# A layer norm's factor moved behind the products that follow it, in eight stages of a twelve-stage attention kernel

### What is the reference?

```python
def _layernorm(x, axis=-1, eps=1e-05):
    m = jnp.mean(x, axis=axis, keepdims=True)
    v = jnp.var(x, axis=axis, keepdims=True)
    return (x - m) / jnp.sqrt(v + eps)
...
x = x + part(_layernorm(x), ...)   # twelve parts in turn
```

### What was edited?

In eight stages XN = X - mean is written right behind the variance, and the transposes start from it. The power and the refinement run meanwhile; their result, the factor, is written to both halves of a 128-row column. Each of these stages multiplies it into the rows of its first products where they leave PSUM: on ScalarE as a copy with a scale, on VectorE as a third operand. Masked attention (layers 1 and 3), cross attention (layer 2), wide attention of layer 3, the self attention of layer 1 and three feed-forward parts (layers 0, 2 and 3) are changed. The other stages keep the norm as it was.

```diff
@@ Norm.vector
         nc.vector.tensor_scalar(M.var[:, 0:1], M.mv[:, 1:2], 1e-5, None, ALU.add).then_inc(S["ln_var"], 1)
+        if self.later:
+            nc.vector.tensor_scalar(M.XN[:, :], M.X[:, :], M.mv[:, 0:1], None, ALU.subtract).then_inc(S["ln_ready"], 1)
         dve.wait_ge(S["ln_var"], 1)
         dve.wait_ge(S["ln_root"], 1)
+        if self.later:
+            y, v, t = M.rstd[:, :], M.var[:, 0:1], M.var[:, 1:2]
+            step(nc.vector.scalar_tensor_tensor(t, y, v, y, ALU.mult, ALU.mult))
+            step(nc.vector.tensor_scalar(t, t, -0.5, 1.5, ALU.mult, ALU.add))
+            for half in range(2):
+                last = nc.vector.tensor_tensor(M.scale[half * SEQ:(half + 1) * SEQ, :], y, t, ALU.mult)
+            last.then_inc(S["ln_scale"], 1)
+            return
...
+    def factor(self, engine, rows=slice(0, SEQ)):
+        engine.wait_ge(self.S["ln_scale"], 1)
+        return self.M.scale[rows, 0:1]
@@ keep_spread (masked attention, wide attention of layer 3)
-        nc.scalar.copy(kept[:, n, :], M.bank[b]).then_inc(done, 1)
+        if factor is None:
+            nc.scalar.copy(kept[:, n, :], M.bank[b]).then_inc(done, 1)
+        else:
+            nc.scalar.mul(kept[:, n, :], M.bank[b], factor).then_inc(done, 1)
@@ cross attention
-                step(nc.vector.tensor_tensor(q[:, :], M.bank[7][0:SEQ, 0:DIM], qrow[0:SEQ, :], ALU.add))
+                step(nc.vector.scalar_tensor_tensor(q[:, :], M.bank[7][0:SEQ, 0:DIM], norm.factor(dve), qrow[0:SEQ, :], ALU.mult, ALU.add))
@@ wide attention, values
-                    nc.vector.tensor_tensor(V[:, part], M.bank[4 + n][0:SEQ, :], vbias[0:SEQ, part], ALU.add).then_inc(S["v_kept"], 1)
+                    nc.vector.scalar_tensor_tensor(V[:, part], M.bank[4 + n][0:SEQ, :], M.scale[0:SEQ, 0:1], vbias[0:SEQ, part],
+                                                   ALU.mult, ALU.add).then_inc(S["v_kept"], 1)
@@ feed-forward of layer 0
-                nc.scalar.activation(score[:, :], M.bank[4][:, 0:E], ACT.Tanh, scale=0.5).then_inc(S["sigmoids"], 1)
+                act.wait_ge(S["factors"], 1)
+                nc.scalar.activation(score[:, :], M.bank[4][:, 0:E], ACT.Tanh, scale=half_factor[:, 0:1]).then_inc(S["sigmoids"], 1)
...
-                                             scale=0.5).then_inc(S["tanhed"], 1)
+                                             scale=half_factor[:, 0:1]).then_inc(S["tanhed"], 1)
...
+                factor = norm.factor(dve, slice(0, P))
+                nc.vector.tensor_scalar(half_factor[:, :], factor, 0.5, None, ALU.mult).then_inc(S["factors"], 1)
+                dve.wait_ge(S["factors"], 1)
+                step(nc.vector.tensor_tensor(half_square[:, :], factor, half_factor[:, :], ALU.mult))
...
-                    nc.vector.scalar_tensor_tensor(x, y, 0.5, M.bank[2 + n % 2][:, 0:m], ALU.mult, ALU.mult).then_inc(S["formed"], 1)
+                    nc.vector.scalar_tensor_tensor(x, y, half_square[:, 0:1], M.bank[2 + n % 2][:, 0:m], ALU.mult, ALU.mult).then_inc(S["formed"], 1)
@@ self attention of layer 1 (q; k and vT likewise)
-                nc.scalar.copy(q[:, :], M.bank[0][:, 0:P]).then_inc(S["qk_out"], 1)
+                nc.scalar.mul(q[:, :], M.bank[0][:, 0:P], factor).then_inc(S["qk_out"], 1)
@@ feed-forward of layer 3 (logits likewise; layer 2: logits, and chosen times the factor)
-                    nc.vector.tensor_tensor(y[:, n, :], M.bank[n], brow[:, n * BANK:(n + 1) * BANK], ALU.add).then_inc(S["biased"], 1)
+                    nc.vector.scalar_tensor_tensor(y[:, n, :], M.bank[n], factor, brow[:, n * BANK:(n + 1) * BANK], ALU.mult,
+                                                   ALU.add).then_inc(S["biased"], 1)
```

More of the change, by code:

```diff
@@ L171, with __init__ @@
 class Norm:
-    NAMES = ("ln_step", "ln_var", "ln_root", "ln_ready", "ln_turned", "ln_kept")
-    def __init__(self, nc, M, S, bank):
-        self.nc, self.M, self.S = nc, M, S
+    NAMES = ("ln_step", "ln_var", "ln_root", "ln_ready", "ln_turned", "ln_kept", "ln_scale")
+    def __init__(self, nc, M, S, bank, later=False):
+        self.nc, self.M, self.S, self.later = nc, M, S, later
         self.bank = M.bank[bank]
@@ L503, in masked_attention @@
                    "fold_by_dve", "fold_by_act", "centre_step") as (block, S):
-            norm = Norm(nc, M, S, 7)
+            norm = Norm(nc, M, S, 7, later=True)
             C = Columns(nc, M, W, S, ctx, "mask", HD ** -0.5)
@@ L537, in _ @@
                 norm.keep(act)
-                keep_spread(nc, act, M, spread, S["spread"], (0, 1), S["spread_kept"])
+                keep_spread(nc, act, M, spread, S["spread"], (0, 1), S["spread_kept"], norm.factor(act, slice(0, P)))
                 nc.scalar.preload_act_table_set("natural_log_exp_and_others")
@@ L1011, in project_spread, with keep_spread @@
         last.then_inc(done, 1)
-def keep_spread(nc, act, M, kept, ready, banks, done):
+def keep_spread(nc, act, M, kept, ready, banks, done, factor=None):
     for n, b in enumerate(banks):
         act.wait_ge(ready, n + 1)
-        nc.scalar.copy(kept[:, n, :], M.bank[b]).then_inc(done, 1)
+        if factor is None:
+            nc.scalar.copy(kept[:, n, :], M.bank[b]).then_inc(done, 1)
+        else:
+            nc.scalar.mul(kept[:, n, :], M.bank[b], factor).then_inc(done, 1)
 def turn_spread(nc, pe, M, kept, ready, banks, done):
@@ L1066, in wide_attention @@
                    "o_by_act", "o_by_dve", "out_ready", "row_ready") as (block, S):
-            norm = Norm(nc, M, S, 7)
+            norm = Norm(nc, M, S, 7, later=not rotary)
             def flat(x):
@@ L1152, in _ @@
                 norm.keep(act)
-                keep_spread(nc, act, M, spread["q"], S["q_spread"], (0, 1), S["q_spread_kept"])
+                factor = None if rotary else norm.factor(act, slice(0, P))
+                keep_spread(nc, act, M, spread["q"], S["q_spread"], (0, 1), S["q_spread_kept"], factor)
                 if not rotary:
-                    keep_spread(nc, act, M, spread["k"], S["k_spread"], (2, 3), S["k_spread_kept"])
+                    keep_spread(nc, act, M, spread["k"], S["k_spread"], (2, 3), S["k_spread_kept"], factor)
                 if rotary:
@@ L1178, in _ @@
                 norm.vector(dve)
+                if not rotary:
+                    norm.factor(dve)
                 if rotary:
@@ L1270, in ffn_L0 @@
         tanh, a, aT = sb("tanh", [P, 2, WIDE]), sb("a", [P, 2, WIDE]), sb("aT", [P, 2, CH, P])
+        half_factor, half_square = sb("half_factor", [P, 1]), sb("half_square", [P, 1])
         W.fetch(number)
@@ L1286, in ffn_L0 @@
         with stage(nc, *Norm.NAMES, "logits", "sigmoids", "gated", "upped", "tanhed", "shaped", "formed", "weighed", "turned", "kept",
-                   "downed", "step", "added") as (block, S):
-            norm = Norm(nc, M, S, 7)
+                   "downed", "step", "added", "factors") as (block, S):
+            norm = Norm(nc, M, S, 7, later=True)
             @block.tensor
@@ L1566, in _ @@
                 act.wait_ge(S["product"], 1)
-                nc.scalar.copy(q[:, :], M.bank[0][:, 0:P]).then_inc(S["qk_out"], 1)
-                nc.scalar.copy(k[:, :], M.bank[1][:, 0:DIM]).then_inc(S["qk_out"], 1)
-                nc.scalar.copy(vT[:, :, :].rearrange("p d j -> p j d"),
-                               M.bank[1][:, DIM:2 * DIM].rearrange("p (j d) -> p j d", d=D)).then_inc(S["v_out"], 1)
+                factor = norm.factor(act, slice(0, P))
+                nc.scalar.mul(q[:, :], M.bank[0][:, 0:P], factor).then_inc(S["qk_out"], 1)
+                nc.scalar.mul(k[:, :], M.bank[1][:, 0:DIM], factor).then_inc(S["qk_out"], 1)
+                nc.scalar.mul(vT[:, :, :].rearrange("p d j -> p j d"),
+                              M.bank[1][:, DIM:2 * DIM].rearrange("p (j d) -> p j d", d=D), factor).then_inc(S["v_out"], 1)
                 for t in range(K.EARLY, K.BEFORE_EXP):
@@ L2097, in _ @@
                 dve.wait_ge(S["routes"], 1)
-                step(nc.vector.tensor_tensor(logits[:, :], M.bank[0][0:SEQ, 0:E], br[0:SEQ, :], ALU.add))
+                factor = norm.factor(dve)
+                step(nc.vector.scalar_tensor_tensor(logits[:, :], M.bank[0][0:SEQ, 0:E], factor, br[0:SEQ, :], ALU.mult, ALU.add))
                 step(nc.vector.tensor_reduce(red[:, 0:1], logits[:, :], AX.X, ALU.max))
@@ L2105, in _ @@
                 step(nc.vector.reciprocal(red[:, 1:2], red[:, 1:2]))
-                step(nc.vector.tensor_scalar(chosen[:, :], chosen[:, :], red[:, 1:2], None, ALU.mult))
+                step(nc.vector.tensor_scalar(chosen[:, :], chosen[:, :], red[:, 1:2], factor, ALU.mult, ALU.mult))
                 dve.wait_ge(S["product"], 1)
@@ L2163, in _ @@
                 dve.wait_ge(S["routes"], 1)
-                step(nc.vector.tensor_tensor(logits[:, :], M.bank[6][:, 0:E], br, ALU.add))
+                factor = norm.factor(dve, slice(0, P))
```

(2 more changed lines are left out.)

### What did one profiled run look like?

The page is one execution under the profiler, slowest core; times in us unless marked ns, Lnnn a source line. Parts: engine busy times, 40 slices in busy tenths (PEclk is TensorE's granted clock), DMA queues, the critical chain, the costliest instruction groups (busy, mean ns, idle before and its releaser), DMA issues. The chain is left out here.

```text
span 557.9 us, 6211 instructions; the slowest of 8 cores (551.7 to 557.9 us)
## 1 busy us (share of the span) xinstructions
PE 454.7 (81%) x2052; PEld 231.6 (42%) x2052; DVE 351.4 (63%) x680; ACT 215.5 (39%) x373; POOL 114.4 (20%) x99
## 2 busy tenths in 40 slices
PE   3999978979667876999988258986746699996975
PEld 1475422335334343445544034435522254453452
DVE  1635689985755522798877865898623259862542
ACT  0534525353120112687336335585211057751101
POOL 0001000784020000058300001082210002860000
PEclk9999989989796888999999556999556799998987
DMA  8990070000297798100053000000401740002940
GB/s 237 331 325 4 1 229 0 0 0 1 69 314 249 237 303 302 55 1 1 0 196 116 1 1 0 0 2 2 188 0 32 273 192 0 1 1 79 321 179 5
DMA packets 6223, 59.26 MB, mean 106 GB/s; under 512 B 1904, under 2 KB 2096, under 8 KB 2992
## 3 DMA queue, kind: packets, MB, share of 16 engines
q1 hardware_dynamic: 5056, 58.74, 31.0%
q10 hardware_dynamic: 1136, 0.13, 0.1%
HBM read 58.74 MB, written 0.13 MB: 106 GB/s over the span
## 5 line engine op out<-in xcount | busy, mean ns | idle before, releaser
L353 POOL TENSOR_TENSOR sums<-sums,weights 128x512 f32<-128x512 f32 (+2 forms) x62 | 85.4, 1377 | 10.8 <-ACT weights L334 4.1
L371 DVE TENSOR_TENSOR weights<-weights,psum 128x512 f32<-128x512 f32 (+2 forms) x104 | 66.9, 676 | 2.5 <-PE psum L270 2.5
L602 PE MATMUL psum<-weights 128*128 128x512 f32 (+1 forms) x104 | 49.7, 625 | 8.8 <-DMA weights<-w_keys 8.8
L340 ACT COPY weights<-psum 128x512 f32<-128x512 f32 (+2 forms) x78 | 45.2, 579 | 22.7 <-PE psum L526 11.8
L530 PE MATMUL psum<-weights 128*128 128x512 f32 (+1 forms) x104 | 48.4, 594 | 0.0
L708 DVE TENSOR_REDUCE key_var<-weights 128x8 f32<-128x1024 f32 (+1 forms) x26 | 31.6, 1218 | 25.3 <-ACT weights L674 25.3
L526 PE MATMUL psum<-QT,weights 128*128 128x512 f32 (+1 forms) x104 | 47.3, 592 | 0.0
L162 POOL TENSOR_TENSOR ln_rstd<-ln_var,power 64x1 f32<-64x1 f32 x11 | 5.9, 540 | 197.3 <-DVE ln_var L184 197.3
L334 ACT ACTIVATE weights<-weights 128x512 f32<-128x512 f32 (+2 forms) x52 | 31.7, 630 | 26.2 <-DVE weights L371 25.3
L334 ACT ACTIVATE weights<-weights,hidden 128x512 f32<-128x512 f32 (+1 forms) x52 | 35.6, 717 | 10.4 <-DVE weights L371 9.5
L674 ACT ACTIVATE weights<-psum 128x1024 f32<-128x1024 f32 (+1 forms) x26 | 26.6, 1023 | 28.9 <-PE psum L602 28.8
(11 more groups left out here) (433 smaller groups left out, 720.6 us busy)
## 6 DMA issues: line engine op xcount, KB each, us to landing
weights<-w_L_q SPq DMA_DIRECT2D x2, 2560.0 KB, 15.8
weights<-w_L_o SPq DMA_DIRECT2D x2, 2560.0 KB, 20.2
weights<-w_L0f_down SPq DMA_DIRECT2D x1, 3328.0 KB, 14.8
weights<-w_L0f_gate SPq DMA_DIRECT2D x1, 3264.0 KB, 21.1
weights<-w_L0f_up SPq DMA_DIRECT2D x1, 3264.0 KB, 29.7
weights<-w_L0x_q SPq DMA_DIRECT2D x1, 3072.0 KB, 17.3
weights<-w_L0x_o SPq DMA_DIRECT2D x1, 3072.0 KB, 27.5
weights<-w_L1f_w SPq DMA_DIRECT2D x1, 3072.0 KB, 13.1
```

Of the source, the lines that this page charges most:

```text
L340: nc.scalar.copy(self.probs[0:m, i, :], self.score_bank(i, m)).then_inc(S["kept"], 1)
L353: tensor_tensor(total[0:m, :], before, self.probs[0:m, j, :], ALU.add).then_inc(done, 1)
L371: nc.vector.tensor_tensor(x, x, M.bank[self.SPREAD[g]][0:m, :], ALU.subtract).then_inc(S["shifted"], 1)
L602: last = nc.tensor.matmul(M.bank[KEY_BANKS[n % 2] + j][0:hi - lo, :], M.ctxT[:, lo:hi], wk[:, at:at + BANK], start=True, stop=True)
```

### What were the times without the change?

| | us |
|---|---|
| timed runs | 558.3 and 586.72 (median 572.51) |
| profiled execution | 559.51 |
| span of its slowest core | 557.9 (other cores 551.7 to 557.9) |
| TensorE busy | 454.7 (81%) |
| VectorE busy | 351.4 (63%) |
| ScalarE busy | 215.5 (39%) |
| GpSimd busy | 114.4 (20%) |

### What did the forecast say?

The prediction took the chain from variance to first products to set each stage's end. Terms of -6.5, -0.3 and +0.8 gave -6 us from the profiled 559.5, so 553.5 us, range 548 to 564.

### What happened to the run time?

New time over old: 1.0113, so slower.

The changed kernel took 565.98 us (median of 11 runs, 564.85 to 610.49), the kernel before 560.66 (median of 10, 558.3 to 586.72): 1.1% slower, a ratio of 1.0113 with an interval of 1.0082 to 1.0144. The profiled execution took 563.6 us. The interval compares executions in which the two dies ran alike, which leaves out four of the 11 (564.98, 567.72, 592.22 and 610.49 us), but pairs of cores held at a lower clock could not be left out, since every one of the 11 had at least one such pair.

What follows compares the result with a forecast made beforehand.

Steps and rivals of the forecast that it cites:

- the gain ends in that wait: 0: Feed-forward of layer 0: TensorE later waits 3.08 us for down weights not hanging on the norm, so gain 0.
- The gain of 1.3 us per stage: Chain at a stage's start: XN follows the variance at once, so the chain loses about 1.3 us per stage.
- these five stages: Both masked attentions, layer 3's wide attention, feed-forwards of layers 2 and 3: first products wait for XNT; 6.5 us gained.
- the prediction's bound: Whole kernel: gain can't well pass eight times 1.3 us; faster by over 2% has a chance of 0.06.
- The factor's time: Last stage's start: the factor is still finished before the first products, about 0.1 us after XN starts now.
- The stages said to gain nearly nothing: Self attention of layer 1 and the cross attention: XNT's copy or TensorE's late arrival limits them; together about 0.3 us gained.
- The price of the scaled evictions: Scaled evictions: 0.1 to 0.2 us each on three stages' chains, 0.8 us added with q, k and VectorE's.
- The way it could end slower: ScalarE's scaled copies: table loads in four stages, 1.28 us each, and every copy slower by 0.2; about 562 us.

### Why was the prediction wrong?

The prediction was 553.5 us, 1.1% faster; measured were 566 us, 1.1% slower.

**The main cause.** In layer 0's feed-forward the shorter pause (2.42 us in place of 3.91) lets TensorE begin at its full clock. About 5 us later pairs of cores go to a steady 0.81 of it and stay there for some 135 us, through the masked attention and the self attention of layer 1. A held core took 562.3 us where a free one of the same execution took 541.6; the masked attention alone took 80.6 in place of 66.6. Three kernels show the cause from three sides. With the whole change, but this stage's transposes held until the factor is there, the kernel took 549.6 us, a ratio of 0.980 to before (one of four runs still had a held pair and took 565.2). With the change in this stage alone it took 576.0, against 560.7 before. With no norm changed and TensorE kept busy in this pause it also took 576.0. Each of the last two had held cores in five of six runs; the sixth, with none, took 560.8 and 562.8. That the start at full clock is what sets the hold off is the likeliest reading of the three, not shown beyond doubt.

**The failing step: "the gain ends in that wait: 0".** The prediction said of layer 0's feed-forward that its earlier start would be swallowed by the wait for the down weights. As a count of that stage this held (on core 0 31.0 us before and 30.3 after; over the eight cores 29.0 and 29.9 on average). It was wrong as an account of what the stage does to the rest: the start was treated as a shift in time only, and its clock was not looked at, though the trace of before showed it at 0.64 and then 0.51 for some 4 us there on core 0.

**The gain of 1.3 us per stage.** The mechanism was right and the term too small. From the variance to the first product the last stage's chain shrank from 2.85 to 1.24 us, 1.6 in place of 1.3, since the subtraction starts behind the variance with no gap and takes 0.34 us in place of 0.40, and the two transposes take 0.34 in place of 0.47. But the shorter pause also spares TensorE much of its slow restart (on core 0 the sixteen first products of layer 1's masked attention took 3.66 us in place of 5.30). On core 0, which was not held, the masked attentions fell from 69.7 to 66.6 and from 69.6 to 67.2 us, the wide attention from 33.9 to 30.7, layer 2's feed-forward from 11.8 to 10.6, and the last stage to its end from 15.8 to 12.3: 13.4 us in these five stages, where 6.5 were predicted. On core 7, where the clock still fell to 0.60 in the last stage, that stage took 13.9 and the five gained 11.7. With the early start taken back in layer 0's feed-forward alone, this gain is seen in the time: 11.2 us. So the prediction's bound, that the gain can't well pass eight times 1.3 us (10.4), fell too.

**The factor's time.** The prediction had the factor finished before the first products. In the last stage it comes 0.41 us after their start (527.77 against 527.36), but 0.27 us ahead of its first reader, so this miss cost nothing there.

**The stages said to gain nearly nothing.** Self attention of layer 1, core 0: 25.8 to 25.4 us. This held. For the cross attention of layer 2 it stays open: over the eight cores it took 58.7 to 61.3 us before and 58.7 to 62.1 after, with no common shift.

**The price of the scaled evictions.** Predicted were 0.1 to 0.2 us each. A bank's copy took 0.585 us and takes 0.687 with the factor; VectorE's fused eviction takes 0.75 in place of 0.69. This held. The Trainium skill (ScalarE: Activation LUTs, What ACT_TABLE_LOAD costs) has about 93 ns for each pointer operand of an activation; the trace agrees, with 102 ns.

**The way it could end slower.** The prediction feared table loads and slower copies, 562 us. ScalarE loads a table nine times on a core before and nine times after, none of them for a scaled copy; the time came out slower by another way, which the prediction did not name.

### What carries over to other kernels?

Shortening TensorE's pauses changes its granted clock as well as the start of the work: here it gave about twice the gain that the durations had promised, and in one stage took it all away. When a change leaves some cores much faster and others slower, look at the spans and clocks of all cores before any line of the slowest one. A single stage's start can be put back to its old pace with one wait, and that is worth trying when most of a change is good.

### What did the runs show of the hardware?

Beside 0.50 and 1.00 the granted clock has a steady third value, 0.81, which a core can keep for some 135 us of dense products. The Trainium skill (TensorE: Matmul & The Clock Gate, Part 1: The HAM clock gate) describes a peak-current limiter at "13/16 clock (1.95 GHz)", which is 0.8125; the trace agrees with that value. The section says that it takes a whole die. Here it took pairs: in the profiled execution of the changed kernel cores 2 and 3 stood at 0.81 while cores 0 and 1 of the same die stood at 1.00, and so on the other die with 4 and 5 against 6 and 7. The timed runs show the same in the spans: in one of 565.12 us cores 2, 3, 6 and 7 took 557.9 to 563.8 us, the other four 539.2 to 548.1. Other runs had all four cores of a die at 0.84 to 0.85 on average (with layer 0's feed-forward alone changed, 577.81 us) or all eight at 0.85 to 0.87 (the whole change, 565.71 us). The measurement decides.

All eight cores ran the masked attention at a clock near 1.00 for some 70 us in the kernel before, so dense work on all cores doesn't bring this state about by itself. A start of layer 0's feed-forward at full clock makes it likely, not certain. With the pause filled or shortened in this one stage alone, five of six runs of each kernel had held cores and one had none (560.8 and 562.8 us); of the kernel before it was one of seven on the same chip (566.1 us), and of the changed kernel with this stage put back to its late start one of four (565.2 us). In each profiled execution of the first two kernels all eight cores started the stage at 1.00 and two were held. Which cores are held stays open, and so does what sets this stage apart: with the whole change core 0 also began the masked attention of layer 1 at 1.00 and kept it.
